# First attention: the last four key blocks of the probability-context product as split f32r passes instead of one full f32 product

## The chip, the cores and the metric

One Trainium2 chip, all 8 of its NeuronCores, one program on each, with no exchange between the cores. The metric is the device time in microseconds of the slowest core for one execution. The changed kernel stands against this one in the same metric.

## What is computed

A two-layer Perceiver block. Only its first step is touched here:

```python
def _L0_xattn_ref(key, value, query, mask, inv_scale_factor, W1, b1, W2, b2, W3):
    q = jnp.einsum('bqd,hd->bqh', query, W1) + b1
    k = jnp.einsum('bkd,hd->bkh', key, W2) + b2
    qk = jnp.einsum('bqh,bkh->bqk', q, k) / inv_scale_factor
    attn = jax.nn.softmax(qk, axis=-1)
    ctx = jnp.einsum('bqk,bkh->bqh', attn, value)
    out = jnp.einsum('bqh,oh->bqo', ctx, W3)
    return out
...
x = x + _L0_xattn_ref(ctx_1024, ctx_1024, _layernorm(x, axis=-1), mask_1_bf0, 32, ...)
```

Keys and values are both the context, 4 batches x 2048 rows x 512. After it come a linear attention, a mixture of eight experts, a second cross attention, a self attention and a quantized feed-forward step, all as they were.

## The kernel before, in words

Every core computes the first attention for all 4 batches (128 queries each), and later steps for its own share. The text calls the four rounds batch 0 to 3. A batch has three pieces of PE work. **Scores** (`a_scores`): 8 halves of 256 keys, each 12 matmuls into banks 0 to 3 (lines L641, L642, L643, the helper `three`). **Turn** (`a_turn`, L693): the 16 blocks of 128 exponentials are transposed in four groups g = 0 to 3 into banks 5, 6, 7 and 5 again. **Mix** (`a_mix`): probabilities times context rows, 16 key blocks summed into bank 4. PE's order is scores(0), turn(0), and then for b = 1 to 3 scores(b), mix(b-1), turn(b), and at the end mix(3). No scheduler is at work: each engine's order is written out by hand in its own block, and semaphores counted up tie the engines together.

A product in f32r ("split") takes each operand as a high part rounded by ACT (a copy with type fp32r) and a low part that DVE forms by a subtraction, and sums high x high, high x low, low x high: three passes (L706, L707, L708). A raw f32 product needs no split and shows in the profile as two records for each matmul (L714).

The context rows of a batch come as four pieces of 1 MB (`a_cn`, c = 0 to 3, three raw buffers, SP line L453). Pieces 0 to 2 are split in halves: `a_high_rows(n)` on ACT (L1025 with output ARR and input AR or TL) into one of four split buffers, then `a_low_rows(n)` on DVE (L1429). That makes NFH = 6 halves a batch, j = 0 to 5; j feeds six matmuls. Piece 3 is used raw, by the four matmuls of L714. The turned probabilities of g = 0 to 2 are split likewise (ACT copy into `a_ph`, DVE subtraction L1442 into `a_pl`), those of g = 3 are copied into `a_pt` as f32.

What sets the order around the change:

- ACT, in batch b: the last halves of scores' context (`a_high`, L1025 with output RR), between them the split rows of batch b-1; then `a_high` of the next batch x4, the two exponentials (L1110), the four copies of the turned probabilities. A split half j of 4 or more waits until mix has consumed half j-4 (`a_pv`), and each waits for its piece to land.
- DVE: the low parts in the same order (L1408 for `a_low`); when all split halves of batch b-1 are done, the two maxima (L1456) and the bias (L1459, L1461) for which the exponentials wait; then two `a_low`, L1442 for g = 0 and 1, `a_low`, L1442 for g = 2, `a_low`, and the scaling of the previous batch's result (`a_take`, L1437).
- SP issues loads in program order and waits inside it: a raw buffer is reloaded when its halves are split (`a_nld`), the one of piece 3 when mix is through (`a_pv`). `a_load_t` (L443) waits for `a_cld`, the count of DVE's L1408.
- After mix(3): ACT rounds the output weights (`a_vh`), DVE subtracts (L1479), then L1437 and the transposes L727.

Of the kernel before, what the change touches and what calls it, by code (L numbers as in the profile page):

```python
# [30 lines left out]
NCH = SK // CH  # L31
# [19 lines left out]
def build(nc, a, out, stages=LAST):  # L51
    ctx = ExitStack()
    with ctx:
# [42 lines left out]
        def v3(ap, n):  # L96
            return ap.rearrange("p (a n) -> p a n", a=n)
# [4 lines left out]
        def arr(kb, n):  # L102

            return ARR[:, (kb - 40) * KB:(kb - 40 + n) * KB]
# [7 lines left out]


        a_ct = [ar(k, 8).rearrange("p (h k n) -> p h k n", h=2, k=KC) for k in (0, 8, 16, 96)]
        NRAW, NSPL, NFH = 3, 4, 6
        a_cn = [v3(x, 4) for x in (ar(24, 8), ar(32, 8), tl(0, 8))]
        a_nh = [v3(arr(k, 4), 2) for k in (48, 64, 104, 112)]
        a_nl = [v3(arr(k + 4, 4), 2) for k in (48, 64, 104, 112)]
        a_wa, a_wb = v3(ar(56, 8), KC), v3(ar(64, 8), KC)
        a_p = ar(72, 8)  # L120
        a_ph, a_pl, a_pt = v3(arr(80, 6), 12), v3(arr(40, 6), 12), v3(ar(86, 2), 4)
        ATB = (5, 6, 7, 5)
        a_qt, a_ao = v3(ar(88, 8), KC), v3(ar(88, 8), NB)
        a_xh, a_xl = v3(rr(0, 8), KC), v3(rr(8, 8), KC)
# [196 lines left out]
        a_phd = sem("a_pt_hi_done")  # L321
        a_pld = sem("a_pt_lo_done")
        a_pv = sem("a_pv")
        A_MIX = NFH + 1

        def a_eaten(n):

# [103 lines left out]
        def _(sp):  # L431
# [13 lines left out]
            def a_load_n(b, c):  # L445
                m = NCH * b + c
                if m >= NRAW:
                    ob, oc = divmod(m - NRAW, NCH)
                    if oc < NCH - 1:
                        sp.wait_ge(a_nld, NFH * ob + 2 * oc + 2)  # L450
                    else:
                        sp.wait_ge(a_pv, A_MIX * (ob + 1))
                sp.dma_start(a_cn[m % NRAW], a["ctx_n"][m]).then_inc(acn_landed[m % NRAW], 16)  # L453

            sp.wait_ge(aw_landed[1], 16)
# [153 lines left out]
        def _(pe):  # L609
# [73 lines left out]
            def a_turn(b):  # L683
                for g in range(4):
                    pe.wait_ge(a_exp, 2 * b + 1 + g // 2)
                    if g == 3:
                        pe.wait_ge(a_pld, 3 * b + 1)
                    elif b and g == 0:
                        pe.wait_ge(a_phd, 4 * b)
                    elif b:  # L690
                        pe.wait_ge(a_pld, 3 * (b - 1) + g + 1)
                    for j in range(4):
                        last = pe.transpose(bank(ATB[g])[:, P * j:P * (j + 1)],  # L693
                                            a_p[:, CH * g + P * j:CH * g + P * (j + 1)], ident[:, :])
                    last.then_inc(a_t, 1)

            def a_mix(b):
                pe.wait_ge(a_qbe, 1)
                if b:
                    pe.wait_ge(a_o, b)  # L700
                for j in range(NFH):
                    pe.wait_ge(a_pld, 3 * b + j // 2 + 1)
                    pe.wait_ge(a_nld, NFH * b + j + 1)
                    s = (NFH * b + j) % NSPL
                    for i in range(2):
                        pe.matmul(bank(4), a_ph[:, 2 * j + i, :], a_nh[s][:, i, :], start=(j == 0 and i == 0), stop=False)  # L706
                        pe.matmul(bank(4), a_ph[:, 2 * j + i, :], a_nl[s][:, i, :], start=False, stop=False)  # L707
                        last = pe.matmul(bank(4), a_pl[:, 2 * j + i, :], a_nh[s][:, i, :], start=False, stop=False)  # L708
                    last.then_inc(a_pv, 1)
                m = NCH * b + 3  # L710
                pe.wait_ge(a_phd, 4 * b + 4)
                pe.wait_ge(acn_landed[m % NRAW], 16 * (m // NRAW + 1))
                for i in range(4):
                    last = pe.matmul(bank(4), a_pt[:, i, :], a_cn[m % NRAW][:, i, :], start=False, stop=(i == 3))  # L714
                last.then_inc(a_pv, 1)

            a_scores(0)
            a_turn(0)
# [304 lines left out]
        def _(act):  # L1023
# [69 lines left out]
            for b in range(NB):  # L1093
                if b:
                    a_high(NHC * b + 4)
                    a_high(NHC * b + 5)
                    a_high_rows(NFH * (b - 1) + 0)
                    a_high(NHC * b + 6)
                    a_high_rows(NFH * (b - 1) + 1)
                    a_high(NHC * b + 7)  # L1100
                    for j in range(2, NFH):
                        a_high_rows(NFH * (b - 1) + j)
                if b + 1 < NB:
                    for n in range(NHR):
                        a_high(NHC * (b + 1) + n)
                act.wait_ge(a_nb, b + 1)
                if b:
                    act.wait_ge(a_t, 4 * b)
                for f in range(2):
                    act.activation(a_p[:, 1024 * f:1024 * (f + 1)], bank(2 * f, 2), ACT.Exp, bias=a_bias[:, b:b + 1],  # L1110
                                   scale=1.0 / 32, accum_out=a_rs[:, 2 * b + f:2 * b + f + 1]).then_inc(a_exp, 1)
                for g in range(4):
                    act.wait_ge(a_t, 4 * b + g + 1)
                    copy(a_ph[:, 4 * g:4 * g + 4, :] if g < 3 else a_pt, v3(bank(ATB[g]), 4)).then_inc(a_phd, 1)
            for j in range(NFH):
                a_high_rows(NFH * (NB - 1) + j)
            act.wait_ge(aw_landed[0], 32)
# [203 lines left out]
        def _(v):  # L1321
# [123 lines left out]
            for b in range(NB):  # L1445
# [24 lines left out]
                a_low_turned(b, 2)  # L1470
                if b + 1 < NB:
                    a_low(NHC * (b + 1) + 3)
                if b:
                    a_take(b - 1)
                v.wait_ge(a_exp, 2 * b + 2)
# [488 lines left out]
```

## Time and profile before

| what | value |
|---|---|
| median of 3 runs | 638.89 us |
| lowest, highest | 636.79, 639.52 us |
| the profiled execution, its own time | 635.99 us |
| span of its slowest core (core 4) | 633.9 us |
| spans of the 8 cores | 625.3 to 633.9 us |
| mean granted clock, cores | 0.978 to 0.989 |
| PE, DVE, ACT busy | 586.5, 456.8, 372.7 us |

Busy times overlap, and a busy share is a mean over stages with different limits. The span is that of one core; the time of the execution lies 2.1 us above it. All rows are of core 4.

### The profile page before, as it was taken

The numbers are of one execution on the slowest core, as the hardware profiler recorded it, in microseconds if no ns is written. First come the engines' busy times: TensorE is split into PE (matmuls) and PEld (weight loads), VectorE is DVE, ScalarE is ACT, GpSimd is POOL, SyncE is SP. The second block draws the span as 40 slices with busy tenths as digits, with TensorE's granted clock in tenths as the row PEclk, the third lists the DMA queues.
The fourth block names the chain that finished last, engine by engine and source line by source line (L and its number), as shares of the span: only waits on it lengthen the run. The fifth ranks groups of instructions, "written<-read, shape, count | busy, mean of one in ns | idle before, by whom it ended". The sixth has DMA issues, their size and how long they took to land.

```text
span 633.9 us, 9521 instructions; the slowest of 8 cores (625.3 to 633.9 us)
## 1 busy us (share of the span) xinstructions
PE 586.5 (93%) x3689; PEld 474.0 (75%) x3690; DVE 456.8 (72%) x663; ACT 372.7 (59%) x582; POOL 19.0 (3%) x50
## 2 busy tenths in 40 slices
PE   6997999998799999999999969989997999999987
PEld 6797978875644677888877758989985788769756
DVE  4556889766557969999989865225968999834754
ACT  1647677635248368777777636551236999823515
POOL 1000000000000000000000000011220000000000
PEclk9989999998999989999999989999999999999998
DMA  6976799786900699999999984754695987799700
GB/s 201 290 243 230 237 309 323 244 275 221 342 10 1 164 333 294 333 338 350 330 319 347 339 301 141 256 193 143 203 259 125 208 171 165 173 322 326 234 1 9
DMA packets 26732, 147.47 MB, mean 233 GB/s; under 512 B 4288, under 2 KB 4544, under 8 KB 13248
## 3 DMA queue, kind: packets, MB, share of 16 engines
q1 hardware_dynamic: 22848, 129.03, 65.8%
q0 software_dynamic: 3840, 17.83, 8.4%
q8 instruction: 30, 0.49, 0.3%
q14 instruction: 14, 0.11, 0.1%
HBM read 130.98 MB, written 3.28 MB: 212 GB/s over the span
## 4 chain that ended last, share of the span: by engine, by line
PE 58%; DVE 18%; DMA 12%; ACT 8%; issue 3%; ACTq 0%; DVEq 0%
PE PS L641 9%; PE PS L643 9%; PE PS L642 9%; PE PS L633 6%; DMA AR<-in_moe_w 5%; PE PS L897 4%; PE PS L714 2%; DMA AR<-in_w1t_f 2%; PE PS L833 2%; DMA AR<-in_w2t_f 2%; PE PS L910 2%; DMA AR<-in_ctx_n 2%; ACT RR L1025 2%; PE PS L706 1%; DVE RR L1569 1%
## 5 line engine op out<-in xcount | busy, mean ns | idle before, releaser
L641 PE MATMUL PS<-RR 128*128 128x256 f32 (+1 forms) x464 | 159.1, 343 | 8.6 <-DVE RR L1628 4.1
L642 PE MATMUL PS<-RR 128*128 128x256 f32 (+1 forms) x464 | 156.1, 336 | 0.0
L643 PE MATMUL PS<-RR 128*128 128x256 f32 (+1 forms) x464 | 155.9, 336 | 0.0
L641 PEld LDWEIGHTS PS<-RR 128*128 128x128 f32 x464 | 90.6, 195 | 22.1 <-issue 7.6
L1025 ACT ACTIVATE RR<-AR 128x1024 fp32r<-128x1024 f32 (+2 forms) x73 | 84.5, 1183 | 32.7 <-PE PS L643 17.3
L643 PEld LDWEIGHTS PS<-RR 128*128 128x128 f32 x464 | 90.4, 195 | 8.6
L642 PEld LDWEIGHTS PS<-RR 128*128 128x128 f32 x464 | 90.6, 195 | 8.0 <-issue 0.2
L1025 ACT ACTIVATE ARR<-AR 128x1024 fp32r<-128x1024 f32 (+1 forms) x54 | 60.8, 1146 | 11.6 <-DMA AR<-in_ctx_n 4.0
L1267 ACT ACTIVATE AR<-PS,d_nbias 128x512 f32<-128x512 f32 x64 | 43.3, 699 | 6.8 <-DVE d_nbias L1762 6.8
L1756 DVE TENSOR_REDUCE d_mx<-PS 128x1 f32<-128x512 f32 x64 | 40.9, 685 | 1.9 <-PE PS L833 1.9
L629 PE MATMUL PS<-ident 128*128 128x128 f32 x304 | 39.5, 284 | 2.6 <-POOL identb L583 2.4
L1408 DVE TENSOR_TENSOR RR<-AR,RR 128x1024 fp32r<-128x1024 f32 x32 | 38.3, 1220 | 4.9 <-ACT RR L1025 4.8
L629 PEld LDWEIGHTS PS<-ident 128*128 128x128 f32 x304 | 37.8, 200 | 5.2 <-POOL identb L583 2.4
L897 PE MATMUL PS<-ident,AR 128*128 128x128 f32 x256 | 39.4, 276 | 1.5 <-ACT AR L1025 0.7
L1574 DVE TENSOR_TENSOR ARR<-AR,ARR 128x1024 fp32r<-128x1024 f32 x32 | 38.9, 1216 | 0.5 <-ACT ARR L1025 0.5
L1025 ACT ACTIVATE AR<-PS 128x512 f32<-128x512 f32 (+1 forms) x46 | 26.0, 606 | 22.5 <-PE PS L643 19.0
L897 PEld LDWEIGHTS PS<-ident,AR 128*128 128x128 f32 x256 | 30.5, 140 | 8.5 <-issue 2.9
L833 PE MATMUL PS<-RR 96*128 96x512 f32 x64 | 30.0, 476 | 3.9 <-ACT AR L1267 3.2
L1032 ACT ACTIVATE root<-rstd 128x1 f32<-128x1 f32 (+1 forms) x9 | 1.8, 203 | 52.5 <-DVE rstd L1355 32.2
L633 PE MATMUL PS<-AR,TL 128*128 128x512 f32 x72 | 31.3, 593 | 1.1 <-ACT TL L1025 1.1
L1569 DVE TENSOR_TENSOR RR<-AR,RR 128x2048 fp32r<-128x2048 f32 x14 | 32.0, 2284 | 0.0
L798 PE MATMUL PS<-ARR,XR 128*128 128x512 f32 x64 | 27.6, 432 | 0.9 <-DVE ARR L1574 0.9
(254 smaller groups left out, 1022.0 us busy)
## 6 DMA issues: line engine op xcount, KB each, us to landing
AR<-in_ctx_t SPq DMA_DIRECT2D x20, 1024.0 KB, 7.4
AR<-in_moe_w SPq DMA_DIRECT2D x20, 1024.0 KB, 14.3
AR<-in_moe_w SPq DMA_DIRECT2D x32, 512.0 KB, 14.2
TL<-in_moe_w SPq DMA_DIRECT2D x12, 1024.0 KB, 13.2
AR<-in_ctx_n SPq DMA_DIRECT2D x11, 1024.0 KB, 9.9
RR<-AR SPq DMA_DIRECT2D x32, 256.0 KB, 5.0
AR<-in_l1a_w SPq DMA_DIRECT2D x3, 2048.0 KB, 16.7
TL<-in_ctx_n SPq DMA_DIRECT2D x5, 1024.0 KB, 8.9
```

The lines of the kernel that those rows point to most:

```text
L629: pe.matmul(bank(i)[:, 0:P], ident[:, :], ident[:, :], start=True, stop=True)
L633: last = pe.matmul(dst, lhs(i), rhs(i), start=(i == 0), stop=(i == k - 1))
L641: pe.matmul(dst, lh(i), rh(i), start=(i == 0), stop=False)
L642: pe.matmul(dst, lh(i), rl(i), start=False, stop=False)
L643: last = pe.matmul(dst, ll(i), rh(i), start=False, stop=(i == k - 1))
L833: pe.matmul(bank(c), d_qs[0:STACK, 4 * (h % 4) + h // 4, :], d_ks[h % NST][0:STACK, CH * c:CH * (c + 1)], start=True, stop=True).then_inc( ...
L897: last = pe.transpose(bank(TB[n % len(TB)])[:, P * j:P * (j + 1)], d_p[h % 2][:, CH * g + P * j:CH * g + P * (j + 1)], ident[:, :])
L1025: return act.activation(dst, src, ACT.Copy)
L1267: act.activation(d_p[h % 2][:, CH * c:CH * (c + 1)], bank(c), ACT.Exp, bias=d_nbias[:, h % 2:h % 2 + 1], scale=float(DH0) ** -0.5, accum_o ...
L1569: v.tensor_tensor(c_wl[u % NWS], c_w12[u % N12], c_wh[u % NWS].bitcast(F32), ALU.subtract) \
L1574: v.tensor_tensor(c_3l[u % 2], c_w3[u % N3], c_3h[u % 2].bitcast(F32), ALU.subtract).then_inc(c_3ld, 1)
L1756: v.tensor_reduce(mx[:, c:c + 1], bank(c), AX, ALU.max).then_inc(d_mxd, 1)
```

## The change

`NFH` goes from 6 to 8: piece 3 is split in halves j = 6 and 7 like the others, and the turned group g = 3 is split into `a_ph` and `a_pl`. The four raw matmuls of a batch go; twelve split ones come. ACT has two more half splits a batch, DVE two more and one more L1442-type subtraction. The buffer of piece 3 is reloaded when its halves are split. Turn group 0 of the next batch waits for the new subtraction, since g = 0 and g = 3 share bank 5.

```diff
-        NRAW, NSPL, NFH = 3, 4, 6
+        NRAW, NSPL, NFH = 3, 4, 8
...
-        a_ph, a_pl, a_pt = v3(arr(80, 6), 12), v3(arr(40, 6), 12), v3(ar(86, 2), 4)
+        a_ph, a_pl = v3(arr(80, 8), 16), v3(arr(40, 8), 16)
...
-        A_MIX = NFH + 1
+        A_MIX = NFH
...
-                    if oc < NCH - 1:
-                        sp.wait_ge(a_nld, NFH * ob + 2 * oc + 2)
-                    else:
-                        sp.wait_ge(a_pv, A_MIX * (ob + 1))
+                    sp.wait_ge(a_nld, NFH * ob + 2 * oc + 2)
...
                     if g == 3:
-                        pe.wait_ge(a_pld, 3 * b + 1)
-                    elif b and g == 0:
-                        pe.wait_ge(a_phd, 4 * b)
+                        pe.wait_ge(a_pld, 4 * b + 1)
                     elif b:
-                        pe.wait_ge(a_pld, 3 * (b - 1) + g + 1)
+                        pe.wait_ge(a_pld, 4 * (b - 1) + (g or 3) + 1)
...
-                    pe.wait_ge(a_pld, 3 * b + j // 2 + 1)
+                    pe.wait_ge(a_pld, 4 * b + j // 2 + 1)
...
-                m = NCH * b + 3
-                pe.wait_ge(a_phd, 4 * b + 4)
-                pe.wait_ge(acn_landed[m % NRAW], 16 * (m // NRAW + 1))
-                for i in range(4):
-                    last = pe.matmul(bank(4), a_pt[:, i, :], a_cn[m % NRAW][:, i, :], start=False, stop=(i == 3))
-                last.then_inc(a_pv, 1)
...
-                    copy(a_ph[:, 4 * g:4 * g + 4, :] if g < 3 else a_pt, v3(bank(ATB[g]), 4)).then_inc(a_phd, 1)
+                    copy(a_ph[:, 4 * g:4 * g + 4, :], v3(bank(ATB[g]), 4)).then_inc(a_phd, 1)
...
                     a_low(NHC * (b + 1) + 3)
+                a_low_turned(b, 3)
                 if b:
                     a_take(b - 1)
```

The first place is DVE's order in the round of scores(1) and mix(0): the split rows of batch 0 (L1429 before, L1419 in the changed file) and what follows them. Before:

```order
L1408 TENSOR_TENSOR RR<-AR,RR 128x1024 x2
L1429 TENSOR_TENSOR ARR<-AR,ARR 128x1024 x3
L1429 TENSOR_TENSOR ARR<-TL,ARR 128x1024 x2
L1456 TENSOR_REDUCE a_mx<-PS 128x1 x2
L1459 TENSOR_SCALAR a_m<-a_mx,a_qb 128x1
L1461 TENSOR_SCALAR a_bias<-a_m,a_qb 128x1
```

and with the change, where the lines are ten lower:

```order
L1398 TENSOR_TENSOR RR<-AR,RR 128x1024 x2
L1419 TENSOR_TENSOR ARR<-AR,ARR 128x1024 x3
L1419 TENSOR_TENSOR ARR<-TL,ARR 128x1024 x2
L1419 TENSOR_TENSOR ARR<-AR,ARR 128x1024 x2
L1446 TENSOR_REDUCE a_mx<-PS 128x1 x2
L1449 TENSOR_SCALAR a_m<-a_mx,a_qb 128x1
L1451 TENSOR_SCALAR a_bias<-a_m,a_qb 128x1
```

Two more subtractions, those of piece 3, stand ahead of the maxima and the bias. The second place is DVE's order just after that bias. Before:

```order
L1408 TENSOR_TENSOR RR<-AR,RR 128x1024 x2
L1442 TENSOR_TENSOR ARR<-PS,ARR 128x512 x2
L1408 TENSOR_TENSOR RR<-AR,RR 128x1024
L1442 TENSOR_TENSOR ARR<-PS,ARR 128x512
L1408 TENSOR_TENSOR RR<-AR,RR 128x1024
L1433 TENSOR_TENSOR a_ri<-a_rs 128x1
```

and with the change:

```order
L1398 TENSOR_TENSOR RR<-AR,RR 128x1024 x2
L1432 TENSOR_TENSOR ARR<-PS,ARR 128x512 x2
L1398 TENSOR_TENSOR RR<-AR,RR 128x1024
L1432 TENSOR_TENSOR ARR<-PS,ARR 128x512
L1398 TENSOR_TENSOR RR<-AR,RR 128x1024
L1432 TENSOR_TENSOR ARR<-PS,ARR 128x512
L1423 TENSOR_TENSOR a_ri<-a_rs 128x1
```

One more subtraction of 128x512 stands ahead of the scaling, and of the `a_low` halves that scores still need. The third place is ACT's order in the same round. Before:

```order
L1025 ACTIVATE ARR<-TL 128x1024 x2
L1025 ACTIVATE RR<-AR 128x1024 x4
L1110 ACTIVATE AR,a_rs<-PS,a_bias 128x1024 x2
```

and with the change:

```order
L1015 ACTIVATE ARR<-TL 128x1024 x2
L1015 ACTIVATE ARR<-AR 128x1024 x2
L1015 ACTIVATE RR<-AR 128x1024 x4
L1100 ACTIVATE AR,a_rs<-PS,a_bias 128x1024 x2
```

The two splits of piece 3 stand ahead of the next batch's four splits and of the exponentials.

## Rows read from the trace of the kernel before

**Rows 1.** The page: busy time, share of the span and instructions of three engines.
```profile
PE 586.5 (93%) x3689; PEld 474.0 (75%) x3690; DVE 456.8 (72%) x663; ACT 372.7 (59%) x582; POOL 19.0 (3%) x50
```

**Rows 2.** Table by stretches: length, busy PE, PEld, DVE, ACT, POOL, clock, DMA share, GB/s.
```profile
72.00:88.00 16.00, 15.87 (x80) 12.16 (x79) 11.88 (x12) 9.95 (x13) 0.00 (x0) 1.00 0.96 296
...
147.00:148.00 1.00, 1.00 (x3) 0.72 (x3) 1.00 (x2) 0.07 (x1) 0.00 (x0) 0.50 0.00 0
```

**Rows 3.** Timeline of PE, batches 0 to 2: start, length, line, count, idle before.
```profile
75.26 0.40 PE L706 MATMUL PS<-ARR 128*128 128x512 f32 x1
...
89.36 0.63 PE L693 MATMUL PS<-ident,AR 128*128 128x128 f32 x4 [0.63 <-DVE ARR L1442]
89.74 0.36 PE L641 MATMUL PS<-RR 128*128 128x256 f32 x1
...
98.45 0.32 PE L641 MATMUL PS<-RR 128*128 128x256 f32 x1
...
116.67 0.36 PE L641 MATMUL PS<-RR 128*128 128x256 f32 x1
...
128.30 0.40 PE L706 MATMUL PS<-ARR 128*128 128x512 f32 x1
...
136.49 3.59 PE L714 MATMUL PS<-TL,AR 128*128 128x512 f32 x8
139.92 1.47 PE L693 MATMUL PS<-ident,AR 128*128 128x128 f32 x12
142.02 0.63 PE L693 MATMUL PS<-ident,AR 128*128 128x128 f32 x4 [0.63 <-DVE ARR L1442]
```

**Rows 4.** Timeline of ACT, the round of mix(0).
```profile
76.91 1.06 ACT L1025 ACTIVATE ARR<-TL 128x1024 fp32r<-128x1024 f32 x1 [3.28 <-PE PS L708]
...
79.24 3.88 ACT L1025 ACTIVATE RR<-AR 128x1024 fp32r<-128x1024 f32 x4
83.45 1.11 ACT L1110 ACTIVATE AR<-PS,a_bias 128x1024 f32<-128x1024 f32 x1 [0.33 <-DVE a_bias L1461]
...
87.89 1.57 ACT L1025 ACTIVATE ARR<-PS 128x512 fp32r<-128x512 f32 x3 [2.14 <-PE PS L693]
```

**Rows 5.** Timeline of DVE, from scores(1) to scores(2).
```profile
66.61 2.60 DVE L1408 TENSOR_TENSOR RR<-AR,RR 128x1024 fp32r<-128x1024 f32 x2 [0.81 <-ACT RR L1025]
...
78.00 2.59 DVE L1429 TENSOR_TENSOR ARR<-TL,ARR 128x1024 fp32r<-128x1024 f32 x2 [1.60 <-ACT ARR L1025]
80.51 2.35 DVE L1456 TENSOR_REDUCE a_mx<-PS 128x1 f32<-128x1024 f32 x2
...
88.52 1.29 DVE L1442 TENSOR_TENSOR ARR<-PS,ARR 128x512 fp32r<-128x512 f32 x2 [2.84 <-ACT ARR L1025]
...
97.05 2.36 DVE L1408 TENSOR_TENSOR RR<-AR,RR 128x1024 fp32r<-128x1024 f32 x2
```

**Rows 6.** DMA issues of piece 3, begun at 74.16, 100.57, 127.50, 146.72: us to landing.
```profile
AR<-in_ctx_n SPq DMA_DIRECT2D x1, 1024.0 KB, 9.5
...
AR<-in_ctx_n SPq DMA_DIRECT2D x1, 1024.0 KB, 10.0
...
TL<-in_ctx_n SPq DMA_DIRECT2D x1, 1024.0 KB, 6.3
...
AR<-in_ctx_n SPq DMA_DIRECT2D x1, 1024.0 KB, 6.8
```

**Rows 7.** Timeline of PE, ACT and DVE, mix(3) and the end of the stage.
```profile
145.70 0.47 PE L706 MATMUL PS<-ARR 128*128 128x512 f32 x1 [3.05 <-DVE ARR L1429]
...
151.35 1.90 ACT L1025 ACTIVATE RR<-AR 128x2048 fp32r<-128x2048 f32 x1
...
153.28 2.29 DVE L1479 TENSOR_TENSOR RR<-AR,RR 128x2048 fp32r<-128x2048 f32 x1 [0.58 <-ACT RR L1025]
...
159.29 0.75 DVE L1437 TENSOR_SCALAR AR<-PS,a_ri 128x512 f32<-128x512 f32 x1 [3.45 <-PE PS L714]
```

**Rows 8.** Waits of SP: who was waited for, us in total, times, longest.
```profile
SPq L489 <- PE PS L633: 49.2, 1, 49.2
```

More of the change, by code:

```diff
@@ L707, in a_mix @@
                         pe.matmul(bank(4), a_ph[:, 2 * j + i, :], a_nl[s][:, i, :], start=False, stop=False)
-                        last = pe.matmul(bank(4), a_pl[:, 2 * j + i, :], a_nh[s][:, i, :], start=False, stop=False)
+                        last = pe.matmul(bank(4), a_pl[:, 2 * j + i, :], a_nh[s][:, i, :], start=False,
+                                         stop=(j == NFH - 1 and i == 1))
                     last.then_inc(a_pv, 1)
-                m = NCH * b + 3
-                pe.wait_ge(a_phd, 4 * b + 4)
-                pe.wait_ge(acn_landed[m % NRAW], 16 * (m // NRAW + 1))
-                for i in range(4):
-                    last = pe.matmul(bank(4), a_pt[:, i, :], a_cn[m % NRAW][:, i, :], start=False, stop=(i == 3))
-                last.then_inc(a_pv, 1)
             a_scores(0)
```

## The prediction

> **What bounds the kernel now.** I read the page first: PE is busy for 93% of the span, DVE for 72% [rows 1]. That is an average over stages, so next the table by stretches for the stage that changes. Between 72 and 88 us, the round of mix(0), PE is busy 15.87 of 16 us at full clock, DVE 11.88, ACT 9.95, and the DMA engines 0.96 of the time at 296 GB/s [rows 2]. PE leads, but the transfers are full too, so any context piece that is needed sooner than now may not be there. Then the timelines. In PE's the reader is to see four marks: mix(0) starts at 75.26, scores(2) at 89.74, scores(3) at 116.67, mix(2) at 128.30 [rows 3]. In ACT's and DVE's: between the last split of a batch and the start of the next scores runs one chain. DVE subtracts, takes the maxima, forms the bias; ACT exponentiates and copies the first turned group; DVE subtracts it; PE turns group 3 into the freed bank; scores begin. Last I read the DMA issues of piece 3 [rows 6].
>
> **The price on PE.** Mix(2) shows the rates cleanly: its 36 split matmuls take 136.49 - 128.30 = 8.19 us, 0.2275 us each; the raw four take 139.92 - 136.49 = 3.43 us [rows 3]. Twelve split ones take 2.73 us. PE saves 0.70 us a batch, 2.8 us in four.
>
> **The price on ACT and DVE.** A batch adds two ACT splits (0.97 us each, four take 3.88 [rows 4]) and two DVE subtractions (two took 2.59 us with a wait in them, 2.3 without [rows 5]), ahead of maxima and bias, and one L1442-type subtraction of 0.6 us (two take 1.29 [rows 5]). The two DMA-side edits cost nothing by themselves: the buffer of piece 3 is freed by the last subtraction in place of the end of mix, which by the sum below comes at 87.2 us in batch 0, where turn began at about 87.25 before.
>
> **The chain from a landing.** The edit that matters is that piece 3 is now wanted by ACT, not by PE's last four matmuls. ACT takes half 4 at 76.91, 1.65 us after mix began [rows 3, 4]; half 6 may start when mix has eaten half 2, two steps of 6 x 0.2275 = 1.365 us later: 79.64. But piece 3 of batch 0 was issued at 74.16 and took 9.5 us: it lands at 83.66 [rows 6], just as PE needed it for the raw product. Nothing before 79 us is changed by the edit, so this landing stays. Call it T. Then, in us after T: ACT splits from 0.1 (an allowance for the signal); DVE follows 1.09 later (78.00 after 76.91 [rows 4, 5]), at 1.2, and works 2.3, to 3.5; from the first maximum to the exponential 83.45 - 80.51 = 2.94 [rows 4, 5], at 6.4; two exponentials, 2.2, to 8.6; the copy of group 0, 0.63 (88.52 after 87.89), to 9.25; DVE's subtraction and the signal, 0.84 (89.36 after 88.52), to 10.1, when group 3 is turned; scores begin 0.38 later (89.74), at T + 10.5 [rows 3, 4, 5]. Mix itself is over at T + 4.9, so PE's saving is hidden behind this chain.
>
> **The sum, batch by batch.**
> Batch 0: 83.66 + 10.5 = 94.15, against 89.74: 4.4 us late.
> Scores(2): half 6 starts at 98.45, right behind DVE's subtraction for it, the first of the two that begin at 97.05 [rows 3, 5], so DVE paces this half. The new L1442-type subtraction stands ahead: 0.65 more (0.6 and a signal), 5.05 late. In scores(1) I cost it at nothing: DVE waited 0.81 us for ACT there [rows 5]; without that cover it is 0.65 again.
> Batch 1: the issue of its piece 3 follows DVE's work and moves from 100.57 to 105.6. Before it took 10.0 us with the loads of the next batch right ahead [rows 6]. Those are issued as DVE frees them and are now spread wider, so I take 6.8, the landing of batch 3's piece, the row it is nearest to; the ends are 4.8 (half of the 9.5, about what the transfer needs by itself at the 296 GB/s of the stretch and a start) and 10.0. Landing 112.4, scores(3) at 122.9, against 116.67: 6.2 late, which takes in that PE had waited for this piece before.
> Scores(3): again 0.65, 6.85 late.
> Batch 2: issue 127.5 + 6.85 = 134.35, 6.3 to land [rows 6]: 140.65; group 3 is turned at + 10.1 = 150.75, against 142.02 [rows 3]: 8.7 late. The fourth subtraction of DVE then stands before its first split of batch 3, for which PE waits 3.05 us [rows 7]: 9.3 late.
> Batch 3: issue 146.72 + 9.3 = 156.0, 6.8 to land: 162.8. Two ACT splits (2.2 with the signal), the output weights 1.93 later on DVE (153.28 after 151.35 [rows 7]), 2.6 for this and two small ones: L1437 at 169.55, against 159.29 [rows 7]: 10.3 late. Before, L1479 lay hidden beside mix(3); its cover is gone.
> **Sum: + 10.3 us.** The profiled execution took 635.99 us: 646.3. It lies 2.9 under the median of 638.89; on the median it is 649.2. I forecast 649 us.
> What follows keeps this. SP sends the stream of expert weights after the second attention step's products (49.2 us of waiting for L633 [rows 8]), so it moves with them.
>
> **A rule against the trace.** In the stretch of mix(0), PE is the busiest engine, and a change that unloads it looks like a gain [rows 2]. The Trainium skill, in Perfetto Trace Analysis, section Identifying the Most-Contended Engine, says to find the engine of highest occupancy, taking weight loads for TensorE, and to optimize that one first; here those are 75% against 72% for DVE, and by that rule this trade of PE time for ACT and DVE time gains up to what PE saves. The trace sides against it for this stage, as the chain from the landing passes through ACT and DVE.
>
> **Rivals.**
> A, faster: the added splits are hidden in ACT's and DVE's free time, and only PE's saving shows. For it: DVE has 4.1 us free of 16 and ACT 6 in the stretch [rows 2]. It decides if piece 3 lands before mix has eaten half 2 and the maxima are not pushed out; batch 0 speaks against both. 638.89 - 2.8 = 636.1 us, 0.44% less; with the waits for raw pieces gone too it would be a little more.
> B, a smaller loss: only batch 0 waits for its piece, later ones land in time. Then half 6 starts 4.4 us after mix begins, and half 7 one step of PE later (0.4 more than in the chain). Scores(3): issue 105.6, mix 0.8 later (as 128.30 after 127.5 [rows 3, 6]), so 106.4 + 4.3 + 0.4 + 10.5 = 121.6, 4.9 late; batch 2 and mix(3) add 0.65, 1.1 and 0.6, the end about nothing: 7 us late, 645.9 on the median, 643.0 on the profiled execution.
> C, a larger loss: transfers stay as full as now and the clock falls. With 10.0 us in batch 1 it is 3.2 later, with 8 in batch 2 another 1.7: 15.2. After PE's idle of 3.05 us the granted clock was 0.50, the 1.2 GHz level, and stood there at 147 us [rows 2, 7]; mix(3) ran nine matmuls at about 0.43 us in place of 0.2275, 1.8 us. In batch 0, PE now waits twice about as long: for half 6, subtracted at T + 2.4 = 86.05 where PE is free at 83.45, and for the first exponential, over at T + 7.5 where mix ends at T + 4.9. That could halve the clock once more: 17 us late, 656.
> D, no change: later stages give the delay back, because the expert weights are the bound there. Against: their stream starts by PE's progress [rows 8]. 638.9.
>
> **How the numbers follow.** Forecast 0.62; B 0.12; C 0.12; D 0.06; A 0.08. A measurement of this kernel tells 0.5%, 3.2 us, from no change. Forecast, B and C are slower by more: 0.86. A lies at the bound, so half of it counts as faster, 0.04, and half as the same, which with D makes 0.10. The range runs from B's low end, 642, to C's, 656, and leaves A and D out (0.14) with a little of C.
>
> **What would show it.** In the changed profile: scores(2) starts near 94.2 us; ACT idles some 4 us for the landing of piece 3 before its seventh split of batch 0; PE idles twice in mix(0) and turn(1), ahead of half 6 and ahead of turn; the exponential of batch 1 starts near 90 us, not at 83.45; scores(3) near 122.9; L1437 near 169.5. L714 is gone. It is wrong if scores(2) starts before 91 us, or if it starts at 94 and the span does not grow by over 6 us: then the chain, or what follows the stage, was misread. If the landing of batch 1 stays at 10 us, term C holds.

## The result, and the profile after

| | before | changed |
|---|---|---|
| median of 4 runs | 637.92 us | 657.51 us |
| lowest, highest | 636.79, 639.52 us | 649.46, 663.13 us |
| the profiled execution, its own time | 635.99 us | 649.46 us |
| spans of its cores | 625.3 to 633.9 us, mean 629.0 | 635.9 to 647.4 us, mean 641.1 |
| ratio (95% interval) | | 1.0213 (1.0139 to 1.0287) |

The ratio leaves disturbed executions out, so that it rests on 649.46 and 653.78 us of the changed kernel, about 651.6 in the mean. The change is slower by 13.6 us, 2.1%; the interval leaves open whether it is more or less than 2%. The slowest core was core 4 before and is core 3 now, so the mean over the cores, 12.1 us more in this execution, says more about the change than the slowest one.

The page of the changed kernel, core 3 (busy time, share, instructions; then two groups of instructions with the idle time ahead of them):

```profile
PE 592.0 (91%) x3706; PEld 480.6 (74%) x3706; DVE 468.7 (72%) x675; ACT 380.7 (59%) x590; POOL 18.9 (3%) x50
...
L701 PE MATMUL PS<-ARR 128*128 128x512 f32 x64 | 27.1, 424 | 9.2 <-DVE ARR L1419 9.2
...
L1419 DVE TENSOR_TENSOR ARR<-AR,ARR 128x1024 fp32r<-128x1024 f32 x22 | 26.1, 1220 | 12.4 <-ACT ARR L1015 12.3
```

PE's share fell from 93 to 91% [rows 1] and the kernel became longer. The second and third row hold the reason in short: the split matmuls waited 9.2 us for DVE's subtraction, and that 12.4 us for ACT's rounding. What ACT waited for is in its timeline. Core 3 began this stage at the same moment in both executions (first exponential of batch 0 at 56.31 before, 56.29 after), so its times can be set side by side. First the marks of the kernel before, ACT and then PE of core 3:

```profile
80.65 1.11 ACT L1110 ACTIVATE AR<-PS,a_bias 128x1024 f32<-128x1024 f32 x1 [0.32 <-DVE a_bias L1461]
...
106.46 1.11 ACT L1110 ACTIVATE AR<-PS,a_bias 128x1024 f32<-128x1024 f32 x1 [0.32 <-DVE a_bias L1461]
```

```profile
86.65 0.36 PE L641 MATMUL PS<-RR 128*128 128x256 f32 x1
...
112.38 0.36 PE L641 MATMUL PS<-RR 128*128 128x256 f32 x1
```

Those are the exponentials of batches 1 and 2 and the starts of scores(2) and scores(3). ACT of the changed kernel, core 3:

```profile
75.55 1.06 ACT L1015 ACTIVATE ARR<-TL 128x1024 fp32r<-128x1024 f32 x1 [0.30 <-PE PS L703]
...
81.18 2.00 ACT L1015 ACTIVATE ARR<-AR 128x1024 fp32r<-128x1024 f32 x2 [4.57 <-DMA AR<-in_ctx_n]
83.09 3.88 ACT L1015 ACTIVATE RR<-AR 128x1024 fp32r<-128x1024 f32 x4
87.49 1.11 ACT L1100 ACTIVATE AR<-PS,a_bias 128x1024 f32<-128x1024 f32 x1 [0.51 <-DVE a_bias L1451]
...
112.94 2.00 ACT L1015 ACTIVATE ARR<-AR 128x1024 fp32r<-128x1024 f32 x2 [4.60 <-DMA AR<-in_ctx_n]
...
119.24 1.11 ACT L1100 ACTIVATE AR<-PS,a_bias 128x1024 f32<-128x1024 f32 x1 [0.51 <-DVE a_bias L1451]
...
146.41 1.11 ACT L1100 ACTIVATE AR<-PS,a_bias 128x1024 f32<-128x1024 f32 x1 [4.12 <-DVE a_bias L1451]
...
161.84 2.17 ACT L1015 ACTIVATE ARR<-AR 128x1024 fp32r<-128x1024 f32 x2 [0.84 <-PE PS L703]
163.91 1.90 ACT L1015 ACTIVATE RR<-AR 128x2048 fp32r<-128x2048 f32 x1
```

ACT stands still for 4.57 and 4.60 us until piece 3 has landed, ahead of the two new splits, and with it the next batch's four splits and the exponentials. Those of batch 1 begin at 87.49, of batch 2 at 119.24; before, on the same core, at 80.65 and 106.46. All cores show such a wait, 3.0 to 5.0 us in batch 0 and 3.5 to 4.7 in batch 1. DVE passes it on:

```profile
82.27 2.36 DVE L1419 TENSOR_TENSOR ARR<-AR,ARR 128x1024 fp32r<-128x1024 f32 x2 [4.40 <-ACT ARR L1015]
84.55 2.35 DVE L1446 TENSOR_REDUCE a_mx<-PS 128x1 f32<-128x1024 f32 x2
...
90.53 0.69 DVE L1432 TENSOR_TENSOR ARR<-PS,ARR 128x512 fp32r<-128x512 f32 x1 [0.81 <-ACT ARR L1015]
...
165.85 2.29 DVE L1470 TENSOR_TENSOR RR<-AR,RR 128x2048 fp32r<-128x2048 f32 x1 [0.56 <-ACT RR L1015]
168.44 0.75 DVE L1427 TENSOR_SCALAR AR<-PS,a_ri 128x512 f32<-128x512 f32 x1
```

and PE has two new idle times a batch, before half 6 and before the exponentials are turned:

```profile
83.64 0.47 PE L701 MATMUL PS<-ARR 128*128 128x512 f32 x1 [2.75 <-DVE ARR L1419]
...
88.75 3.53 PE L688 MATMUL PS<-ident,AR 128*128 128x128 f32 x16 [2.13 <-ACT AR L1100]
92.03 0.36 PE L638 MATMUL PS<-RR 128*128 128x256 f32 x1
...
115.39 0.47 PE L701 MATMUL PS<-ARR 128*128 128x512 f32 x1 [2.78 <-DVE ARR L1419]
...
123.28 0.36 PE L638 MATMUL PS<-RR 128*128 128x256 f32 x1
...
132.55 0.36 PE L638 MATMUL PS<-RR 128*128 128x256 f32 x1 [0.30 <-DVE RR L1398]
...
154.38 0.77 PE L701 MATMUL PS<-ARR 128*128 128x512 f32 x1 [3.69 <-DVE ARR L1419]
```

The sixteen transposes took 3.53 us here, where twelve and four took 1.47 and 0.63 before, with a wait of 0.63 between them [rows 3]. The granted clock tells why (stretch, length, busy PE, PEld, DVE, ACT, POOL, clock, DMA share, GB/s; core 3):

```profile
87.00:88.00 1.00, 0.00 (x0) 0.00 (x0) 0.96 (x3) 0.51 (x1) 0.00 (x0) 1.00 0.91 287
...
90.00:91.00 1.00, 1.00 (x7) 1.00 (x6) 0.47 (x1) 0.74 (x2) 0.00 (x0) 0.50 0.97 205
...
92.00:93.00 1.00, 1.00 (x11) 1.00 (x10) 1.00 (x2) 0.80 (x2) 0.00 (x0) 1.00 0.95 328
...
116.00:117.00 1.00, 1.00 (x4) 0.81 (x3) 1.00 (x2) 1.00 (x2) 0.00 (x0) 0.50 1.00 311
...
155.00:156.00 1.00, 1.00 (x4) 0.81 (x3) 1.00 (x2) 0.11 (x1) 0.00 (x0) 0.50 0.00 0
```

After the idles it stood at 0.50, the 1.2 GHz level, at 90, 116 and 155 us, and back at full at 92. The landings of piece 3, issued at 71.44, 103.42, 134.70 and 155.40 (us to landing last):

```profile
AR<-in_ctx_n SPq DMA_DIRECT2D x1, 1024.0 KB, 9.7
...
AR<-in_ctx_n SPq DMA_DIRECT2D x1, 1024.0 KB, 9.5
...
TL<-in_ctx_n SPq DMA_DIRECT2D x1, 1024.0 KB, 5.2
...
AR<-in_ctx_n SPq DMA_DIRECT2D x1, 1024.0 KB, 4.8
```

**Where the time went.** From the first exponential of batch 0 to the last scaling (L1437 before, L1427 after), the stage takes 99.8 to 102.7 us on the eight cores before, 100.66 in the mean, and 109.5 to 113.3 now, 111.14 in the mean: 10.5 us more. The spans grew by 12.1 in the mean. Of the other 1.6 us, 0.4 came before the stage, which began a little later in the mean, and 1.2 after it. Nearly all that came after is core 3's: it is 11.8 us late at the end of the stage and 19.7 at the end of its span, 7.9 us more, while the other seven cores take 0.2 us longer after the stage. Core 4 is only 3.1 late at its end, having begun the stage 2.6 us earlier. Why core 3 lost 7.9 us after the stage was not tested.

### The profile page after: what moved, and what is told of

Its sections match the earlier page's. It is cut to its first block, busy times and chain, and to the rows that moved or that the text cites. A ratio compares the mean times of both kernels' runs of the same rounds, so it can differ in the third digit from the quotient of the medians.

```text
span 647.4 us, 9586 instructions; the slowest of 8 cores (635.9 to 647.4 us)
## 1 busy us (share of the span) xinstructions
PE 592.0 (91%) x3706; PEld 480.6 (74%) x3706; DVE 468.7 (72%) x675; ACT 380.7 (59%) x590; POOL 18.9 (3%) x50
## 4 chain that ended last, share of the span: by engine, by line
PE 44%; DVE 22%; DMA 19%; ACT 11%; issue 4%; SPq 0%; ACTq 0%; DVEq 0%
PE PS L638 8%; DMA AR<-in_moe_w 8%; PE PS L639 7%; PE PS L640 7%; PE PS L887 3%; PE PS L630 3%; DMA AR<-in_l1a_w 3%; DMA AR<-in_ctx_n 3%; ACT RR L1015 2%; DMA AR<-in_w1t_f 2%; DVE RR L1398 2%; DMA AR<-in_w2t_f 2%; PE PS L823 2%; PE PS L900 2%; DVE ARR L1419 2%
## 5 line engine op out<-in xcount | busy, mean ns | idle before, releaser
L638 PE MATMUL PS<-RR 128*128 128x256 f32 (+1 forms) x464 | 159.7, 344 | 10.1 <-DVE RR L1619 4.1
L1015 ACT ACTIVATE ARR<-AR 128x1024 fp32r<-128x1024 f32 (+1 forms) x60 | 67.0, 1137 | 24.7 <-PE PS L703 9.3
L1565 DVE TENSOR_TENSOR ARR<-AR,ARR 128x1024 fp32r<-128x1024 f32 x32 | 38.9, 1215 | 0.5 <-ACT ARR L1015 0.5
L1015 ACT ACTIVATE AR<-PS 128x512 f32<-128x512 f32 (+1 forms) x42 | 23.5, 606 | 21.7 <-PE PS L640 20.6
L701 PE MATMUL PS<-ARR 128*128 128x512 f32 x64 | 27.1, 424 | 9.2 <-DVE ARR L1419 9.2
L1419 DVE TENSOR_TENSOR ARR<-AR,ARR 128x1024 fp32r<-128x1024 f32 x22 | 26.1, 1220 | 12.4 <-ACT ARR L1015 12.3
```

The source lines that it names most:

```text
L638: pe.matmul(dst, lh(i), rh(i), start=(i == 0), stop=False)
L1015: return act.activation(dst, src, ACT.Copy)
L1419: v.tensor_tensor(a_nl[n % NSPL], a_cn[m % NRAW][:, 2 * (n % 2):2 * (n % 2) + 2, :], a_nh[n % NSPL].bitcast(F32), ALU.subtract).then_inc(a ...
```

## The experiments

Three theories stood. **The series**: the landing wait and the added work lie one behind the other in one chain (wait, ACT splits, DVE subtractions, maxima, exponentials, turn, scores), as the prediction had it. **The work**: what costs is the added ACT and DVE work ahead of the maxima, and the wait is incidental. The third is **the landing** alone: only that ACT's queue stops. The expectations of e1 to e4 speak of a landing theory, in which wait and chain are not yet told apart; it forecast a cost of its own for the wait (e2). The series in the strict sense, each part cheap and both together dear, was put on record with e7, after e2 and e3.

**How they are measured.** The other three chips granted lower clocks than the first: the kernel before takes 655 to 656 us there. On chips 11 and 12 most cores have a mean clock of 0.93 to 0.94, and 0.78 to 0.82 within the stage; on chip 1 the traced cores have 0.92 to 0.97, and 0.85 to 0.92 within the stage. So besides the ratios I compare the spans of single cores of like mean clock, over all executions (mean us, number of spans, standard error; spans of one execution are not quite independent, so the errors are on the small side):

| kernel | clock 0.97 and up | less its own chip's before | clock 0.925 to 0.944 |
|---|---|---|---|
| first chip: before | 629.0 (8) | | |
| first chip: changed | 640.6 (24, 0.8) | +11.6 | |
| chip 11: before | 628.8 (40, 0.5) | | 649.4 (139, 0.2) |
| e1, changed, fourth buffer | 631.3 (26, 0.6) | +2.5 | 647.6 (64) |
| e2, before, wait alone | 630.1 (18, 1.0) | +1.3 | 649.6 (59) |
| e3, before, work alone | 630.7 (6, 1.4) | +1.9 | 649.0 (69) |
| e4, changed, reordered | 633.7 (14, 1.0) | +4.9 | 649.0 (24) |
| chip 12: before | 629.9 (12, 0.8) | | 649.9 (36, 0.4) |
| e7, before, wait and work | 638.9 (10, 1.6) | +9.0 | 651.9 (30) |
| r3, changed | 639.2 (6, 2.3) | +9.3 | 651.2 (33, 0.5) |
| e8, as e1 | 633.0 (6, 1.2) | +3.1 | 648.6 (24, 0.4) |
| e9, fourth buffer, reordered, filler | 631.8 (2, 3.5) | +1.9 | 649.5 (30, 0.6) |

The traces give the length of the stage itself on the same cores (us, mean, number of cores of the one profiled execution; the low clock is 0.78 to 0.82 within the stage):

| kernel | stage, clock 0.97 and up | stage, low clock |
|---|---|---|
| before | 100.7 (8) | no trace |
| changed | 111.1 (8) | 113.1 (8, r3) |
| e1; e8, changed, fourth buffer | 103.1 (2); no trace | 108.6 (6); 108.8 (8) |
| e2, before, wait alone | no trace | 111.1 (8) |
| e3, before, work alone | no trace | 111.0 (8) |
| e4, changed, reordered | no trace | 110.7 (8) |
| e7, before, wait and work | 110.0 (2) | 113.8 (6) |
| e9, fourth buffer, reordered, filler | 101.9 (2) | 108.5 (6) |

**e1: take the wait away by a fourth raw buffer.** Tile Y is free in this stage after the layer norm; pieces are then loaded a batch ahead.

```diff
-        NRAW, NSPL, NFH = 3, 4, 8
-        a_cn = [v3(x, 4) for x in (ar(24, 8), ar(32, 8), tl(0, 8))]
+        NRAW, NSPL, NFH = 4, 4, 8
+        a_cn = [v3(x, 4) for x in (ar(24, 8), ar(32, 8), tl(0, 8))] + [Y[:, :, :]]
...
-            for c in range(NCH - 1):
+            for c in range(NCH):
+                if c == NCH - 1:
+                    sp.wait_ge(ln_turned, KC + 1)
                 a_load_n(0, c)
...
-                    a_load_n(b + 1, 0)
-                    a_load_n(b + 1, 1)
+                    for c in range(NCH):
+                        a_load_n(b + 1, c)
```

> The changed kernel with a fourth raw buffer for the context pieces (in Y, which is free in this stage), so that each piece c has its own and piece 3 is issued long before it is wanted. Measure: the first attention from the first exponential to the last L1437/L1427, mean over the 8 cores; it is 100.7 us in the kernel before and 111.2 in the changed one. Landing theory (most of the loss is the wait for piece 3 ahead of the chain to the exponential): the wait goes, what is left is the longer chain, about 0.8 + 0.65 + 0 to 0.7 + 0.65 + 1.1 + 0.6 + 0.5 us: stage near 105, whole run within 1% of before. Work theory (the added splits alone cost it, the landing is incidental): stage stays at 110 to 111 us.

Measured: 651.98 us, ratio to before 0.9959 (0.9923 to 0.9996). At full clock +2.5 us where the change has +11.6; the stage took 103.1 us on the two cores of full clock, where 105 was forecast. ACT no longer waits for piece 3 on any core; core 7:

```profile
76.90 1.06 ACT L1014 ACTIVATE ARR<-Y 128x1024 fp32r<-128x1024 f32 x1 [0.30 <-PE PS L702]
...
78.26 1.06 ACT L1014 ACTIVATE ARR<-Y 128x1024 fp32r<-128x1024 f32 x1 [0.30 <-PE PS L702]
...
83.43 1.11 ACT L1099 ACTIVATE AR<-PS,a_bias 128x1024 f32<-128x1024 f32 x1 [0.32 <-DVE a_bias L1450]
```

All the added work is still there, and the exponential comes at 83.43, 27.2 us after the first of the batch before (56.26), where the change on core 3 took 31.2 and the kernel before 24.3. Three quarters of the loss (9.1 of 11.6 us) hang on the landing being waited for. The kernel before was not run with the fourth buffer alone, so what the buffer would give there is not in this comparison.

**e2: the wait alone**, in the kernel before. ACT waits for piece 3 where the new splits would stand, and does nothing with it.

```diff
+            def a_landing(b):
+                m = NCH * b + 3
+                act.wait_ge(acn_landed[m % NRAW], 16 * (m // NRAW + 1))
...
                     for j in range(2, NFH):
                         a_high_rows(NFH * (b - 1) + j)
+                    a_landing(b - 1)
```

> The kernel before, with one wait more in each batch: ACT waits for piece 3 to land after split half 5, where the changed kernel must, and does nothing with it. Landing theory: in batch 0 ACT goes on at T instead of 79.3, the four a_high take 3.9 us, so the exponential is near T + 4.0 and scores(2) near T + 8.1, some 2 us late; the same again in batch 1, little in batches 2 and 3: stage near 104.7 us, the run 0.5 to 0.8% slower. Work theory: nothing is late without the splits, stage at 100.7 us.

Measured: 654.62 us, ratio 1.0002 (0.9949 to 1.0056); at full clock +1.3 us. The wait is there (ACT of core 7, stage clock 0.80), yet the exponential follows 3.8 us after it, as only the four splits for scores are between:

```profile
81.20 3.90 ACT L1025 ACTIVATE RR<-AR 128x1024 fp32r<-128x1024 f32 x4 [3.21 <-DMA AR<-in_ctx_n]
85.01 1.09 ACT L1116 ACTIVATE AR<-PS,a_bias 128x1024 f32<-128x1024 f32 x1
```

By itself the wait costs next to nothing: +1.3 us with an error of 1.1 at full clock, +0.2 at the low one. The forecast for it, 2 us late in each of batches 0 and 1 and the run 0.5 to 0.8% slower, missed, and the landing theory falls. No core of this trace ran at full clock, so how the wait was covered there is not seen.

**e3: the work alone**, in the kernel before: two ACT copies and two DVE subtractions of the size of the new ones, into scratch, that wait for mix's progress and for no landing. This kernel and e7 do this work beside the reference's and leave nothing out.

```diff
+            def a_extra_high(b):
+                for i in range(2):
+                    act.wait_ge(a_pv, A_MIX * b + 3 + i)
+                    copy(Y[:, 2 * i:2 * i + 2, :], v3(a_p[:, 1024 * i:1024 * (i + 1)], 2)).then_inc(x_extra, 1)
...
+            def a_extra_low(b):
+                for i in range(2):
+                    v.wait_ge(x_extra, 2 * b + i + 1)
+                    v.tensor_tensor(Y[:, 2 * i:2 * i + 2, :], v3(a_p[:, 1024 * i:1024 * (i + 1)], 2),
+                                    Y[:, 2 * i:2 * i + 2, :], ALU.subtract)
```

> The kernel before, with the added work of a batch but no wait for piece 3: after split half 5 ACT makes two more copies of 128x1024 (of the old probabilities into scratch, each after mix has eaten halves 2 and 3), DVE two more subtractions of that size ahead of the maxima. Landing theory: this alone costs 0.7 us in batch 0, about nothing in batch 1 (PE waits for its raw piece there anyway), 1.1 in batch 2: stage near 102.5 us, run within 0.5% of before. Work theory: stage at 109 us or more.

Measured: 654.66 us, ratio 1.0005 (0.9968 to 1.0042); at full clock +1.9 us, on six spans (error 1.5), and 0.4 less than before at the low clock. Its trace, like e2's, has no core of full clock. Neither part alone makes the loss. That left two readings, the series or some third thing in the change, and e7 was made to tell them apart.

**e7: both together**, in the kernel before: e2's wait, then e3's work.

```diff
             def a_extra_high(b):
+                m = NCH * b + 3
+                act.wait_ge(acn_landed[m % NRAW], 16 * (m // NRAW + 1))
                 for i in range(2):
```

> The kernel before, with the wait of e2 and the work of e3 together: after split half 5 ACT waits for piece 3 to land and then makes the two scratch copies, DVE the two scratch subtractions ahead of the maxima. Chain theory (wait and work in series, from the landing to the exponential, neither alone enough): exponential near T + 6.4, scores(2) near T + 10.5, stage 8 to 9 us longer than before at full clock, though e2 and e3 alone cost 1 to 2 us each. If the two only add, 3 us in all; the loss of the change would then lie in what this kernel lacks, the fourth L1442-type subtraction and PE's split passes.

Measured: 657.65 us, the kernel before on this chip 655.97; at full clock +9.0 us (standard error about 1.8), where the two parts have +1.3 and +1.9, and the changed kernel on the same chip (r3) +9.3 (error about 2.4). That is 5.8 us over the sum of the parts, with an error of about 2.5. The traces say it more sharply: at the low clock the stage took 113.8 us, 2.7 and 2.8 more than in e2 and e3, and on the two cores of full clock 109.1 and 111.0, where the kernel before took 99.8 to 102.7 on the first chip. Core 2, at a mean clock of 0.98; its piece 3 was issued at 71.32 and took 8.1 us, so it landed at 79.42:

```profile
79.43 2.00 ACT L1026 ACTIVATE Y<-AR 128x1024 f32<-128x1024 f32 x2 [2.94 <-PE PS L709]
...
81.35 3.88 ACT L1026 ACTIVATE RR<-AR 128x1024 fp32r<-128x1024 f32 x4
...
85.75 1.11 ACT L1120 ACTIVATE AR<-PS,a_bias 128x1024 f32<-128x1024 f32 x1 [0.52 <-DVE a_bias L1480]
```

Here the profile puts ACT's wait down to PE, since the copy waits on both; its start 0.01 us after the landing tells which came last. The exponential is 6.3 us after the landing, as in the changed kernel (87.49 - 81.14). The series is shown: wait and work cost little each and some 9 us one behind the other at full clock, and nothing of the PE side of the change (split passes, bank order, fourth turned group) is needed for it.

**e4 and e6: the changed kernel, reordered** so that piece 3's splits stand behind the next batch's splits on ACT and behind maxima and bias on DVE. The landing then has the time of four splits to come in.

```diff
-                    for j in range(2, NFH):
+                    for j in range(2, NFH - 2):
                         a_high_rows(NFH * (b - 1) + j)
                 if b + 1 < NB:
                     for n in range(NHR):
                         a_high(NHC * (b + 1) + n)
+                if b:
+                    for j in range(NFH - 2, NFH):
+                        a_high_rows(NFH * (b - 1) + j)
```

> The changed kernel with the last two split halves of a batch moved behind what does not need them: on DVE behind the maxima and the bias, on ACT behind the four a_high of the next batch. The landing is as late as before. If the loss is the chain that runs from the landing through both subtractions, the maxima and the bias to the exponentials, scores begin near T + 7.2 and no longer T + 10.5 to 10.9: 3.5 us less in each of batches 0 and 1, 1 to 1.5 in batch 2: stage near 103 us. If the late landing costs by itself, whatever stands behind it, the stage stays within 2 us of 111. Work theory: the same work is done, 111.

> As e4, on the chip of this group: the changed kernel with the last two halves behind the maxima and the bias on DVE and behind the four a_high on ACT. Landing theory in its chain form: stage near 103 to 105 us at the full clock. If the wait for the piece costs by itself, or the added work does: 109 to 111.

Measured: e4 at full clock +4.9 us, less than half of the change's. Its runs as a whole gave no usable ratio (median 667.77 of 6); its stage at the low clock is 110.7 us against 113.1 of the changed kernel. e6 took 657.72 us on chip 1, where the kernel before took 655.70. Over the spans of this chip at clocks of 0.950 to 0.969 it is 641.6 us (21 spans, error 0.6) against 643.9 (18, 0.9) of the changed kernel (r2) and 638.0 (20, 0.5) of the kernel before: 3.6 and 5.9 late. The stage, on cores 0 to 3: 107.0 us in e6, 110.4 in r2, 103.6 in the kernel before (r1). So the reorder gives back some half of the loss, less than the 103 to 105 us that were forecast for full clock. ACT of e6, core 3, then DVE and PE of the same core:

```profile
78.53 3.89 ACT L1015 ACTIVATE RR<-AR 128x1024 fp32r<-128x1024 f32 x4
82.33 1.99 ACT L1015 ACTIVATE ARR<-AR 128x1024 fp32r<-128x1024 f32 x2
84.22 1.09 ACT L1103 ACTIVATE AR<-PS,a_bias 128x1024 f32<-128x1024 f32 x1
```

```profile
79.80 2.35 DVE L1449 TENSOR_REDUCE a_mx<-PS 128x1 f32<-128x1024 f32 x2
```

```profile
90.10 0.36 PE L638 MATMUL PS<-RR 128*128 128x256 f32 x1
```

The maxima are taken at 79.80, before piece 3 is there (issued at 72.81, landed at 82.21); scores(2) begin 7.9 us after the landing where the change has 10.9. That is the chain with the maxima and four splits taken out of it; the two splits of piece 3 still stand ahead of the exponentials.

**r1, r2 and r3, both kernels unchanged beside the experiments.**

> The kernel before, unchanged, for its profile on the chip of this group: 100.7 us from the first exponential to the last L1437, mean over the cores, where the granted clock is as in the first profile; more where it is lower.

> The changed kernel, unchanged, on the chip of this group. Landing theory: ACT waits for piece 3 in batches 0 and 1 on every core, the stage is 10 to 11 us longer than before at the same clock; at a lower clock PE takes longer over everything, the splits and the landing have more time, and the loss shrinks. Work theory: the loss is the same at any clock.

> The changed kernel, unchanged, as the reference of this group: scores(2) 10.5 to 11 us after the landing of piece 3 of batch 0, stage 10 to 11 us longer than before at full clock, half of that at a clock of 0.9 in the stage.

Measured: 655.04, 659.96 and 655.85 us. The change's loss depends on the clock: +11.6 and +9.3 us at 0.97 and up, +5.9 at 0.950 to 0.969, +1.3 at 0.925 to 0.944 (r3: 651.2 against 649.9, error 0.6). On chip 1 the same low band has +3.8 (r2: 652.2 on 10 spans against 648.4 on 18, error 1.6), so the loss there is smaller than at full clock but not settled to the microsecond. In the last band on chip 12, PE runs at 0.81 within the stage (r3, core 0):

```profile
76.00:78.00 2.00, 2.00 (x9) 1.67 (x8) 0.00 (x0) 1.02 (x1) 0.00 (x0) 0.81 1.00 229
```

**e8: e1 again** beside r3, on chip 12.

> As e1, on the chip of this group: stage 103 us at full clock and no wait of ACT for a piece. Chain theory: the difference to the changed kernel is its whole wait, 7 to 8 us at full clock.

Measured: 652.63 us; +3.1 us at full clock, and at the low clock 648.6 us against 649.9 of before. Both signs of e1 came again: with the landing taken out, change and buffer together gain 1.3 to 1.8 us where PE is slow and lose 2.5 to 3.1 where it is fast. The difference to the changed kernel at full clock is 6.2 us (error about 2.5), forecast 7 to 8. The traces show where the gain comes from. At the low clock scores(3) start 28.8 us after scores(2) in e1, on each of its six slow cores, with PE busy 27.98 us of 28.77 on core 0; in e2 it is 29.2 us on all eight, with PE busy 28.76 of 29.22 on core 0. So 0.45 us of PE's saving shows in a batch.

**e5: a filler** of 12 matmuls whose result nobody reads, ahead of mix(3), with the fourth buffer, in the kernel before, to price the halved clock.

```diff
+            keep_clock(0, 12)
             a_mix(NB - 1)
```

> The kernel before with a fourth raw buffer (so no piece is late) and twelve filler matmuls before mix(3), so that PE does not idle there. Landing theory: the waits for pieces in batches 1 and 2 go (1.0 and more on PE), and if the filler keeps the clock, the nine matmuls of mix(3) at 0.43 us run at 0.23, 1.8 us less: stage near 98 us, 0.4% faster than before. Work theory says nothing of it.

Measured: 653.92 us; at clocks of 0.950 to 0.969, 636.2 (20 spans, 0.5) against 638.0 of before. PE's idle ahead of mix(3) went from 3.05 us in r1 to 0.37, core 0 of e5:

```profile
148.67 0.47 PE L705 MATMUL PS<-ARR 128*128 128x512 f32 x1 [0.37 <-DVE ARR L1429]
```

and from the start of mix(3) to the scaling it took 12.7 us, against 15.2 on core 0 of r1; in the mean over the eight cores 12.6 against 14.4, so filler and buffer save 1.8 us here, as forecast. For the whole run nothing follows: e5's spans had a mean clock of 0.958 and those of before 0.955, so the 1.8 us of span can't be told from the clock, and at the low clock of this chip e5 is not faster (649.4 against 648.4): inconclusive.

**e9: everything**, fourth buffer, reorder and filler, on the changed kernel.

> The changed kernel with all three: fourth raw buffer, the order of e4, twelve filler matmuls ahead of mix(3). Chain theory: exponentials no longer behind the splits nor behind a landing, mix(3) at full clock: 2 to 3 us under e8, so level with the kernel before or 0.3% under it. If PE's saving of 0.7 us a batch were real and free it would come 2.8 us under before; if DVE is the bound by then, level with e8.

Measured: 656.29 us; 631.8 us at full clock, on two spans only, and 649.5 at the low one. No better than e8 at the low clock, where 2 to 3 us were forecast, and nothing that beats before at the full one: there the stage took 101.9 us on two cores, 1.2 less than in e1 and 1.2 more than before. No version measured at full clock was faster than the kernel before; where most cores have the low clock the changed kernel with a fourth buffer is, by 0.4% in e1 and, by the spans of the low clock, 0.2% in e8.

## Why the prediction was right, and where its terms were off

The forecast, slower by 10.3 us, held in direction and range, and its mechanism is shown by e7, e1 and e4. Measured were 13.6 us on the slowest core; the stage itself is 10.5 us longer. Step by step:

- **The chain from a landing.** Core 3, batch 0, after T = 81.14: exponential at T + 6.35 (forecast 6.4), scores(2) at T + 10.9 (10.5), in batch 1 scores(3) at T + 10.4; in batch 2 group 3 is turned at T + 10.2 (10.1). The 0.4 over in batch 0 is turn at half clock.
- **Batch 0.** Scores(2) at 92.03 on core 3 against 86.65 on it before, 5.4 late. On core 4, from which the prediction was read, they are at 90.84, but the stage began at 56.21 there in place of 58.82: 34.6 us after it against 30.9, 3.7 late. Each core counted from its own start of the stage, the eight are 4.3 late in the mean, forecast 4.4. The prediction named a start of scores(2) before 91 us as a sign of being wrong, and on core 4 it is there by the clock reading:

```profile
90.84 0.56 PE L638 MATMUL PS<-RR 128*128 128x256 f32 x1
```

  That sign took the start of the stage as fixed; it moved by 2.6 us on this core, so the reading says nothing about the chain.
- **Scores(2) and scores(3), 0.65 each for the new subtraction.** In scores(3) half 6 starts at 132.55, 9.27 us after half 0, where it took 98.45 - 89.74 = 8.71 in scores(2) before [rows 3] and six halves at speed take 8.64 (72 matmuls of 0.12): about 0.6, with 0.30 of it as PE's idle time.
- **Batch 1: the mis-sized term.** The prediction said "I take 6.8" for the landing; it took 9.5 (8.5 to 9.5 on all cores), 2.7 us more. Delayed issues did not thin the traffic: the DMA share was 1.00 at 116 us. Scores(3) were 10.9 late on core 3, not 6.2: 1.0 from batch 0, 2.7 from the landing, and 1.0 because core 3 had waited less for this piece before than core 4 had (it took 8.6 us there, not 10.0, and the chain came out 0.4 shorter). Over the eight cores, each from its own start of the stage, scores(3) are 8.5 late. "If the landing of batch 1 stays at 10 us, term C holds": its landing part did.
- **Batches 2 and 3: off the other way.** Piece 3 landed in 5.2 and 4.8 us on core 3 (4.7 to 6.4 and 4.7 to 7.0 over the cores), forecast 6.3 and 6.8. Before the end, ACT waited on core 3 not for it but for PE ([0.84 <-PE PS L703]), on cores 1, 2 and 7 for the landing, 1.4 to 1.7 us. On core 3 mix(3) ran some 14 matmuls at 0.43 us in place of 0.2275 after an idle of 3.69 us, nine before. From the start of mix(3) to the scaling it took 14.06 us, against 13.59 [rows 7].
- **The sum.** The stage is 10.5 us longer, forecast 10.3, because the errors have opposite signs: a longer landing in batch 1 and more half clock against shorter landings in 2 and 3. So the total is better than its terms, and that is luck. In the metric, the slowest core, 13.6 us against 10.3 leaves 3.3 that no term of the prediction holds; the one late part seen outside the stage is that of core 3 after it.
- **Nothing given back.** "What follows keeps this" held for the delay of the stage; rival D falls. On core 3, the slowest now, 7.9 us more came after it, 1.2 in the mean; the prediction had no term for this.
- **PE's saving, 0.70 us a batch, hidden.** In line with the trace, and with e1 at the low clock, where 0.45 us a batch of it show once the landing is out of the way.

Rival A (work hidden) falls by e7; with the fourth buffer it holds at the low clock and not at the full one (e1). B (only batch 0 waits) falls: ACT waited in batch 1 on every core. (Its sum takes 4.3 us where its text has 4.4.) C held in part, the landing and the clock, and would have come too high by its 8 us landing in batch 2.

What PE's occupancy promised, a gain, e8 shows from both sides, with the buffer's share in it unknown: 1.3 us gained at the low clock, 3.1 lost at full clock. So the rule of the Trainium skill weighed in the prediction (Perfetto Trace Analysis, Identifying the Most-Contended Engine) holds here where PE is slow and the landing is out of the chain, and not for this change.

## What to carry to other kernels

Before work moves from a busy engine to idle ones, ask which data that work needs and when these land: a wait of 4 us in the queue of an engine with 40% free time is a wait for all that is queued behind it. Wait and work can each be nearly free and cost 9 us in series, so test them together as well as apart. If a landing is in the chain, give it a buffer of its own first; if a queue must hold the wait, put it behind what others wait for.

## What the runs showed of the hardware

- **The clock fell after short idles, but not always.** With PE idle 2.75 and then, after 3.0 us of matmuls, 2.13 us, the granted clock stood at 0.50 for the transposes; after the 2.78 us in batch 1 and the 3.69 us ahead of mix(3) too. The same idle can leave it up: in r1, PE of cores 0 and 2 idled 3.05 us ahead of mix(3), and the microsecond at 150 us, inside mix(3), had 0.50 on core 0 and 1.00 on core 2:

```profile
150.00:151.00 1.00, 1.00 (x4) 0.81 (x3) 1.00 (x2) 0.73 (x1) 0.00 (x0) 0.50 0.00 0
...
150.00:151.00 1.00, 1.00 (x6) 0.84 (x5) 1.00 (x2) 0.97 (x2) 0.00 (x0) 1.00 0.00 0
```

  The Trainium skill, in TensorE: Matmul & The Clock Gate, section What's actually happening, gives 1.2 GHz as the level of an idle engine and 2.4 GHz as that of a busy one; the rows at 90 and 155 us, just after idles, and at 92 us agree with these levels.
- **Chips differ.** The same kernel took 637.9 us on the first chip and 655 to 656 on three others; on chips 11 and 12 most cores had 0.81 in this stage and a few full clock. The Trainium skill, in TensorE: Matmul & The Clock Gate, section Seeing it yourself, tells of a peak-current limit that sets a whole die to 13/16 of full speed, 81.2%; the 0.81 of the row agrees. That it takes the whole die does not fit here: in e9, from 100 to 110 us, cores 0 and 1 stood at 0.81 and cores 2 and 3 of the same die at 1.00.
- **The clock changes what the change costs.** A loss of 9 to 12 us at full clock shrinks to 1.3 on chip 12, where PE runs at 0.81, and with the fourth buffer a loss of 2.5 to 3.1 turns into a gain of 1.3 to 1.8. I read that as mix taking longer and covering splits and landing; it is argued, no run takes it apart.
- **The same 1 MB piece lands in 5 us or in 10.** In full traffic (DMA share 0.91 to 1.00) piece 3 took 9.7 and 9.5 us on core 3, at the end of the stage 5.2 and 4.8. When its issue in batch 1 moved by 4 to 6 us against the start of the stage, it landed hardly faster: 9.2 us in the mean of the eight cores, against 9.6 before.
